# Layer 0 of a two-layer kernel: gate products copied out of PSUM, one Silu pass of 1024 columns at the end of a step, and another order in the first part

**Profile.** How to read it: one execution, slowest core, us unless ns; L and a number is a source line. 1 busy time by engine, 2 the same in 40 slices (tenths; PEclk the granted TensorE clock), 3 DMA queues, 4 the chain that set the end, 5 groups by cost and what they waited for, 6 DMA issues and landing times.

```text
span 1326.8 us, 20476 instructions
## 1 busy us (share of the span) xinstructions
PE 1186.5 (89%) x7000; PEld 957.9 (72%) x7000; DVE 858.7 (65%) x2371; ACT 623.6 (47%) x1521; POOL 626.5 (47%) x480
## 2 busy tenths in 40 slices
PE   4979889888888889992799999999999999999998
PEld 3767666666666667771577888888888888888886
DVE  5875464555545454746586776767767777777677
ACT  3225646455553646532255454454544544544443
POOL 5696653436353443304446354453544536345251
PEclk9989998899998999995899999999999999999999
DMA  5524330214123121005302011020110201102021
GB/s 184 184 93 128 103 121 33 80 48 143 49 80 112 49 80 65 1 9 198 104 14 80 1 43 38 8 72 1 48 33 9 72 1 48 33 13 68 1 80 64
DMA packets 35766, 85.92 MB, mean 65 GB/s; under 512 B 3664, under 2 KB 4304, under 8 KB 35024
## 3 DMA queue, kind: packets, MB, share of 16 engines
q1 hardware_dynamic: 35664, 84.62, 20.0%
HBM read 74.12 MB, written 10.49 MB: 64 GB/s over the span
## 4 chain that ended last, share of the span: by engine, by line
PE 30%; DVE 8%; ACT 5%; POOL 4%; issue 3%; DMA 2%; DVEq 0%; ACTq 0%; POOLq 0%
PE c_gp L143 7%; PE c_gp L145 7%; PE c_gp L144 7%; ACT c_pr L1456 4%; DVE c_cross L1552 3%; PE c_gp L1396 3%; POOL c_w_l L1694 2%; DMA c_w_raw<-in_w 2%; PE c_s_ps L1369 2%; PE c_t_ps L1386 2%; DVE c_p_l L1591 1%; PE c_gp L1400 1%; DVE c_pr L1584 1%; POOL c_q_rot L1704 1%; DVE c_q_rot L1559 1%
## 5 line engine op out<-in xcount | busy, mean ns | idle before, releaser
L143 PE MATMUL c_gp<-xnT_h,c_w_h 128*128 128x512 f32 x384 | 156.0, 406 | 9.2 <-POOL c_w_l L1694 9.2
L145 PE MATMUL c_gp<-xnT_h,c_w_l 128*128 128x512 f32 x384 | 152.7, 398 | 0.0
L144 PE MATMUL c_gp<-xnT_l,c_w_h 128*128 128x512 f32 x384 | 152.7, 398 | 0.0
L874 DVE TENSOR_TENSOR a_pT_l<-a_t_ps,a_pT_h 128x384 f16<-128x384 f32 x128 | 71.2, 556 | 115.3 <-ACT a_pT_h L728 113.0
L1694 POOL TENSOR_TENSOR c_w_l<-c_w_raw,c_w_h 128x512 fp32r<-128x512 f32 x80 | 103.7, 1301 | 71.3 <-ACT c_w_h L1431 71.3
L1456 ACT ACTIVATE c_pr<-c_pr,c_negm 128x128 f32<-128x128 f32 (+1 forms) x256 | 113.0, 443 | 41.5 <-DVE c_negm L1574 41.2
L722 ACT ACTIVATE a_pr<-a_pr,a_negm 128x128 f32<-128x128 f32 (+1 forms) x256 | 98.4, 448 | 70.8 <-DVE a_negm L868 70.7
L1704 POOL TENSOR_TENSOR c_q_rot<-c_q_rot,c_cross 128x512 f32<-128x512 f32 x64 | 82.8, 1294 | 82.2 <-DVE c_q_rot L1559 82.0
L728 ACT CAST a_pT_h<-a_t_ps 128x384 f16<-128x384 f32 x128 | 60.4, 472 | 126.8 <-PE a_t_ps L638 126.8
L1552 DVE TENSOR_TENSOR c_cross<-c_gp,c_sin 64x512 f32<-64x512 f32 x160 | 110.2, 689 | 4.7 <-PE c_gp L145 1.1
L143 PE MATMUL c_gp<-c_w_h,c_oT_h 128*128 128x512 f32 x256 | 105.0, 410 | 8.3 <-DVE c_v_l L1563 8.1
(11 more groups left out here) (181 smaller groups left out, 3266.8 us busy)
## 6 DMA issues: line engine op xcount, KB each, us to landing
c_w_raw<-in_w SPq DMA_DIRECT2D x80, 256.0 KB, 2.7
a_raw_z<-in_gu_z SPq DMA_DIRECT2D x14, 512.0 KB, 3.8
a_raw_s<-in_gu_s SPq DMA_DIRECT2D x14, 512.0 KB, 3.7
a_raw_w<-in_gu_w SPq DMA_DIRECT2D x14, 512.0 KB, 3.8
a_qk<-qk SPq DMA_DIRECT2D x4, 1024.0 KB, 4.8
a_raw_z<-in_dn_z SPq DMA_DIRECT2D x7, 512.0 KB, 3.8
a_raw_s<-in_dn_s SPq DMA_DIRECT2D x7, 512.0 KB, 3.7
a_raw_w<-in_dn_w SPq DMA_DIRECT2D x7, 512.0 KB, 3.8
```

What stands on the lines that cost most here:

```text
L143: pe.matmul(out, lh, rh, start=(k == ks[0]), stop=False)
L144: pe.matmul(out, lh, rl, start=False, stop=False)
L145: last = pe.matmul(out, ll, rh, start=False, stop=(k == ks[-1]))
```

**Old kernel.**

| | before |
|---|---|
| median of 3 runs | 1325.07 us (1323.66 to 1327.75) |
| profiled execution: its own time, its span | 1328.62 us, 1326.8 us |
| mean granted TensorE clock | 0.958 of full speed |
| PE busy in the span | 1186.5 us (89%) |
| DVE, ACT, POOL busy | 858.7 us (65%), 623.6 us (47%), 626.5 us (47%) |
| 0 to 40 us: PE busy | 21.57 us |
| 40 to 80 us: PE busy | 38.41 us |
| 80 to 120 us: PE busy | 30.46 us |
| 160 to 200 us: PE busy | 32.51 us |
| 200 to 500 us: PE busy | 88.75, 85.42, 85.93 us in each 100 us |
| 600 to 1326 us: PE busy | 675.30 us |

**Computes.**

```python
# inputs: x [4,256,512]; layer 0: Wqkv, Wout, q/k LayerNorm weights, group-quantised
# gate, up (512x1792) and down (1792x512); layer 1: wq, wk, wv, wo, weight_real, bias
# layer-0 attention
qkv = jnp.einsum('bsd,ed->bse', hidden_states, Wqkv)
qkv = jnp.clip(qkv, -CLIP_QKV, CLIP_QKV)
q, k, v = jnp.split(qkv, [D_MODEL, 2 * D_MODEL], axis=-1)
q = _layer_norm(q, q_ln_w, q_ln_b)
k = _layer_norm(k, k_ln_w, k_ln_b)
...
scores = jnp.einsum('bqhd,bkhd->bhqk', q, k) * scale     # 32 heads of 16, ALiBi, causal
...
probs = jax.nn.softmax(scores, axis=-1)
out = jnp.einsum('bhqk,bkhd->bqhd', probs, v).reshape(B, S, D_MODEL)
return jnp.einsum('bsd,ed->bse', out, Wout)
...
# layer-0 FFN
gate_proj = dequantize(gate_w, gate_s, gate_z, GROUP_SIZE, dt)   # (w - z) * s
up_proj = dequantize(up_w, up_s, up_z, GROUP_SIZE, dt)
down_proj = dequantize(down_w, down_s, down_z, GROUP_SIZE, dt)
gate = jax.nn.silu(jnp.dot(x, gate_proj))
up = jnp.dot(x, up_proj)
return jnp.dot(gate * up, down_proj)
...
# the whole
xn = _layernorm(x, axis=-1)
s = _L0_attn_ref(xn, ...)
g = _silu(_L0_ffn_ref(xn, ...))
x = x + s * g
xn = _layernorm(x, axis=-1)
s = _L1_attn_ref(xn, ...)      # 32 query heads, 8 key/value heads of 128, RoPE
g = _silu(_L1_ffn_ref(xn, ...))
x = x + s * g
```

**Modification.** In the FFN of layer 0, ACT no longer applies Silu to each gate half (512 columns) straight from PSUM. It copies each half from its PSUM bank to SBUF as soon as its product is complete, which frees the bank, and at the end of the step in which the second half came it makes one Silu pass over all 1024 columns in SBUF. `gated` is now counted once for each gate tile, and the product with the up half waits for the whole pass. The planner no longer keeps the bank of the first gate half until the second is done.

The first part has another order. DVE centres q and k later than it takes their moments, and takes its wait for the LayerNorm weights with it. POOL prepares those weights after the row statistics of tile 4. The staging of the first eight heads moves, on ACT and POOL, from the end of b = 2 to its middle. Dequantisation job 0 moves on POOL from the end of b = 1 to the end of b = 2 and into b = 3 (its subtraction on DVE from b = 0 to b = 1), and job 1 leaves the first part and goes to the first attention steps.

```diff
--- before.py
+++ after.py
@@ -174,9 +174,8 @@
...
             if kind in ("G", "U", "OUT"):
                 opened[piece[:3]] = len(order) - 1
-        elif (kind, c) != ("G", 0):
+        else:
             del opened[piece[:3]]
-            opened.pop(("G", a, 0), None)
         pe[at[0]][at[1]].append(piece)
@@ -186,8 +185,7 @@
...
 
     def put_other(at, piece):
-        while piece[3] == 0 and any(kind in ("G", "U") and len(order) - k >= GB - (kind == "G" and c == 0 and ("G", a, 1) not in opened)
-                                    for (kind, a, c), k in opened.items()):
+        while piece[3] == 0 and any(kind in ("G", "U") and len(order) - k >= GB for (kind, a, c), k in opened.items()):
             put_ffn(at)
@@ -229,12 +227,12 @@
...
     events = {}
     used = set()
-    previous = 3
+    previous = -1
     for j, (kind, n) in enumerate(jobs):
-        if j < 2:
+        if j < 1:
             continue
         if kind == "gu":
-            free = at["U", n - 2, 1][-1] + 1
+            free = at["U", n - 2, 1][-1] + 1 if n >= 2 else 0
             need = at["G", n, 0][0]
@@ -323,7 +321,8 @@
...
         rw_loaded, rz_loaded, rs_loaded = (sem("b_" + n) for n in ("rw_loaded", "rz_loaded", "rs_loaded"))
         subbed, deq_hi, deq, deq_lo = (sem("b_" + n) for n in ("subbed", "deq_hi", "deq", "deq_lo"))
-        gated, h_full, h_hi, h_lo, added = (sem("b_" + n) for n in ("gated", "h_full", "h_hi", "h_lo", "added"))
+        gate_copied, gated, h_full, h_hi, h_lo, added = (
+            sem("b_" + n) for n in ("gate_copied", "gated", "h_full", "h_hi", "h_lo", "added"))
         ln = LayerNorm(sem, "0", (lambda t: xr[:, t % XB, :], st, mv, ve, rs, mhalf, xn, s_ps, xnT_h, xnT_l, ident))
@@ -354,7 +353,7 @@
...
             if kind == "P":
                 return clipped, 3 * SK * (a // SK) + SK * c + a % SK + 1
-            return {"G": (gated, NHALF * a + c + 1), "U": (h_full, NHALF * a + c + 1), "D": (added, NT * a + c + 1),
+            return {"G": (gate_copied, NHALF * a + c + 1), "U": (h_full, NHALF * a + c + 1), "D": (added, NT * a + c + 1),
                     "Q": (qT_done, a + 1), "K": (kT_done, a + 1), "OT": (oT_lo, a + 1),
@@ -500,12 +499,10 @@
...
             load_qk(0)
             store_qk(1)
+            store_qk(2)
+            store_qk(3)
             load_raw_zs(1)
             load_raw_w(1)
-            store_qk(2)
-            store_qk(3)
-            load_raw_zs(2)
-            load_raw_w(2)
             for s, slot in enumerate(PLAN):
@@ -727,14 +724,18 @@
...
                 act.copy(pT_h[:, i % 2, e, :], t_ps[:, 0:3 * P]).then_inc(pT_hi, 1)
 
-            def silu(it, half):
+            def gate_out(it, half):
                 n = NHALF * it + half
...
                 else:
                     act.wait_ge(v_lo, NT)
-                act.activation(act_v[:, half, :], held(("G", it, half)), ACT.Silu).then_inc(gated, 1)
+                act.copy(act_v[:, half, :], held(("G", it, half))).then_inc(gate_copied, 1)
+
+            def silu(it):
+                act.wait_ge(gate_copied, NHALF * (it + 1))
+                act.activation(act_v[:, :, :], act_v[:, :, :], ACT.Silu).then_inc(gated, 1)
 
@@ -769,6 +770,10 @@
...
                     weight_hi(12)
                     weight_hi(13)
+                if b == 2:
+                    for j in range(SK):
+                        for c in range(2):
+                            stage_hi(0, j, c)
                 if b == B - 1:
@@ -782,11 +787,7 @@
...
                     weight_hi(14)
                     weight_hi(15)
-                if b == 2:
-                    for j in range(SK):
-                        for c in range(2):
-                            stage_hi(0, j, c)
-            late = []
+            late, ready = [], []
             for s in range(NS + 3):
@@ -801,9 +802,10 @@
...
                     for use in done[s][p]:
                         kind, a, c = use
-                        if kind == "G" and c == 1:
-                            silu(a, 0)
-                            silu(a, 1)
+                        if kind == "G":
+                            gate_out(a, c)
+                            if c == 1:
+                                ready.append(a)
                         elif kind == "U":
@@ -813,6 +815,9 @@
...
                         stage_hi(s // 4 + 1, p, 0)
                         stage_hi(s // 4 + 1, p, 1)
+                for it in ready:
+                    silu(it)
+                ready = []
 
@@ -836,7 +841,10 @@
...
                 dve.wait_ge(qk_moments, n + 1)
                 dve.tensor_scalar(qk_ve[:, m:m + 1], qk_mv[:, m, 1:2], EPS, None, ALU.add).then_inc(qk_shift, 1)
-                if n == 0:
+
+            def centre(b, c, j):
+                m, x = 2 * c + j, (qf, kf)[c][:, j, :]
+                if b == 0 and c == 0 and j == 0:
                     dve.wait_ge(lnw_ready, 2)
@@ -887,7 +895,7 @@
...
                 v = act_v[:, half, :]
                 gp_in(dve, use)
-                dve.wait_ge(gated, NHALF * it + half + 1)
+                dve.wait_ge(gated, it + 1)
                 dve.tensor_tensor(v, held(use), v, ALU.mult).then_inc(h_full, 1)
@@ -930,6 +938,8 @@
...
                 clip(b, 0, 0)
                 moments(b, 0, 0)
+                if b:
+                    centre(b, 0, 0)
                 if more:
@@ -940,16 +950,22 @@
...
                     weight_lo(8)
                     weight_lo(9)
+                    ln.dve_norm(dve, t)
+                    centre(b, 0, 0)
+                centre(b, 0, 1)
                 if more:
-                    ln.dve_norm(dve, t)
+                    if b:
+                        ln.dve_norm(dve, t)
                     stats(t + 1)
...
                 clip(b, 1, 0)
                 moments(b, 1, 0)
+                centre(b, 1, 0)
                 clip(b, 1, 1)
                 moments(b, 1, 1)
+                centre(b, 1, 1)
                 if more:
@@ -959,10 +975,8 @@
...
                 if more:
                     ln.dve_lo(dve, t + 1)
-                if b == 0:
+                if b == 1:
                     dequant_sub(dve, 0)
-                if b == 2:
-                    dequant_sub(dve, 1)
             dve.wait_ge(rel_loaded, 16)
@@ -1031,14 +1045,14 @@
...
             for n in range(5, 8):
                 weight_lo(n)
+            rstd(0, 0, 0)
+            ln.pool_rstd(pool, 4)
             pool.wait_ge(const_loaded, 32)
             for m in range(2):
                 pool.tensor_tensor(lnw[:, m, :], lnw[:, m, :], inv_slope[:, :], ALU.mult).then_inc(lnw_ready, 1)
-            rstd(0, 0, 0)
+            rstd(0, 0, 1)
             for n in range(10, 12):
                 weight_lo(n)
-            ln.pool_rstd(pool, 4)
-            rstd(0, 0, 1)
             bias(0, 0, 0)
@@ -1053,9 +1067,6 @@
...
                 if more:
                     ln.pool_rstd(pool, (b + 2) * SK)
-                if b == 3:
-                    dequant(pool, "mulh", 1)
-                    dequant(pool, "mul", 1)
                 rstd(b, 0, 1)
@@ -1064,8 +1075,12 @@
...
                     weight_lo(12)
                     weight_lo(13)
+                if b == 2:
+                    for j in range(SK):
+                        for c in range(2):
+                            stage_lo(0, j, c)
                 if b == 3:
-                    dequant(pool, "lo", 1)
+                    dequant(pool, "mul", 0)
                 rstd(b, 1, 0)
@@ -1073,13 +1088,10 @@
...
                     weight_lo(14)
                     weight_lo(15)
+                if b == 2:
                     dequant(pool, "mulh", 0)
-                    dequant(pool, "mul", 0)
+                if b == 3:
                     dequant(pool, "lo", 0)
-                if b == 2:
-                    for j in range(SK):
-                        for c in range(2):
-                            stage_lo(0, j, c)
             late, later = [], []
```

**Estimate beforehand.** The prediction took PE to bound layer 0, idle in places while waiting for work other engines do in order. Its terms, -3 - 0.5 - 4 + 2.5 = -5 us, gave 1320 us, range 1311 to 1329.

**After the run.** Run time went up by 0.56%.

The changed kernel takes 1332.56 us (median of 17 runs, 1329.16 to 1339.55) against 1325.97 us of the kernel before on the same chip: ratio 1.0056, 95% interval 1.0038 to 1.0073. It is slower, by 0.56% or some 7.4 us (the medians lie 6.6 us apart). The profiled execution took 1339.55 us with a span of 1337.8 us; that is 7 us above its own median, and the one shown of before, 1328.62 us, is 3 us above its median. So single traces say where time goes, and only the timed ratios say how much. One execution of the kernel with the gate copies and the late pass alone took 3941.90 us, three times the others, and is in no ratio.

What follows compares the result with a forecast made beforehand.

Steps and rivals of the forecast that it cites:

- The new order of the first part, jobs included: First part and moved dequantisation jobs: net -3 us for staging ahead of job 0, and -0.5 us for centring.
- what job 1 costs in the steps: Stagings of steps 1 and 2: three POOL operations of about 2.5 us and a load DVE waits for, about 2 us more.
- the end of PE's wait for the staged heads: First part, at 91.79 us: staging ahead of job 0 removes nearly all of PE's 6.73 us wait, -6.5 us.
- the centring: First part, DVE: centring that waited for LayerNorm weights gains little, as the next operation waits for x, -0.5 us.
- the late end of job 0: Job 0 ends at the end of POOL's list, so the first gate product waits some 1.5 us.
- the staging that no longer stands behind the Silu table load: Attention steps: staging and first split leave the queue behind Silu and its load; part of PE's 10.0 us wait goes, -4 us.
- the late pass on the loop through the turned tile: Attention steps: copy, load and pass stand before the second split on the `t_ps` loop, some 0.2 us each of 14, +2.5 us.
- The strongest way to slower: Each of 14 late passes delays the split by 0.6 us copy and 0.6 us Silu: +17 against -7.5 us, 1334 us; slower 0.17.

**Why the prediction was wrong.**

The prediction was 1320 us, 5 us faster, and the change is 0.56% slower, outside the range.

**The main cause.** The dequantisation of job 1, moved out of the first part into the first attention steps, is what makes the kernel slower. With job 1 alone moved the kernel before goes from 1325.4 to 1331.6 us (ratio 1.0046, 1.0030 to 1.0062), 6.1 us. With jobs 0 and 1 both put back where they were, the changed kernel falls from ratio 1.0056 to 1.0007: the rest of the change together leaves the time as it was, since the gate part's gain of 4.0 us is used up by some 4.9 us for the new order of staging and centring. In the changed kernel's trace the attention starts 1.7 us earlier than before and is 13.1 us later five steps on.

**The steps that failed.** The new order of the first part, jobs included, was to gain 3.5 us and cost 8.1 us when it was run without the gate part (ratio 1.0061, 1.0046 to 1.0075). Two terms of it were mis-sized: what job 1 costs in the steps, given as 2 us and measured as 6.1 us, and what the end of PE's wait for the staged heads gives. The latter and its neighbours (-6.5 us for that wait, -0.5 us for the centring, +1.5 us for the late end of job 0) come to -5.5 us; the measured 8.1 us less the 6.1 us of job 1 leaves some 2 us on the slower side, an estimate from two ratios that is not clear of zero but is clear of -5.5 us.

**What comes back in the first steps.** The prediction gave 1.5 us for the first gate product's wait for job 0 and 2 us for job 1. The first wait was 3.24 us. For the second, steps 0 to 5 took 45.9 us instead of 31.1 us, 14.8 us in all, and 7.3 us of it is there with job 1 alone moved (38.4 us). The prediction counted job 1 as three POOL operations among the stagings, with a load for which DVE waits. It did not follow the chain: POOL's last operation of a job frees the buffer, then the load of the next job runs, then DVE subtracts, in order and ahead of the splits that PE waits for, and then POOL works again. In the kernel before, DVE waited 1.92 us for the first load within the steps. With the chain one job longer it waited 3.64 us for the load of job 1 and 7.86 us for that of job 3, and PE 5.09 us for the split behind the latter. To put that one subtraction three places later took its wait away, and the kernel took 1337.0 us, ratio 1.0087 (1.0063 to 1.0111), no faster than without that edit. So that wait by itself was not the price; that the slack of the whole chain is, fits this and the longer waits, but is argued and not tried.

**The clock.** The prediction had no term for it. Over the same 194 matmul records from step 0 to step 5 PE's granted clock was 0.81 instead of 0.95, and PE was busy for 33.9 us instead of 28.3 us; so 5.5 us of the 14.8 us are slower matmuls and 9.3 us waits.

**The first part: one wait gone, others in its place.** The prediction took 6.5 us for the wait of PE for the staged heads, which was 6.73 us, and said that staging ahead of job 0 removes it. It did, and PE still began the attention only 1.7 us earlier. PE came to its turn of the last tile of x 2.2 us late (64.17 instead of 62.00 us), and from there to the attention it gained 3.9 us (40.16 instead of 44.05 us). A wait of 3.30 us for DVE had appeared 4 us further on: the split of v on DVE took 2.70 us instead of 0.69 us, started 0.19 us after POOL had begun the first operation of job 0, and the clipping of q that frees PE's bank stood behind it. So 2.0 us of the 3.30 us are that split. After the wait PE ran for some 3 us at the 1.2 GHz level, matmuls of 0.63 us instead of 0.40 us, about as long as before behind the 6.73 us. With the jobs in their old places the same reordering of staging and centring gained nothing either: the 6.73 us became 3.08 + 2.00 us of waits for banks, and against the kernel with the gate copies and the late pass alone (ratio 0.9970) it cost 0.37% (ratio 1.0007). The wait read in the profile hid others behind it. For the 2.70 us the Trainium skill has a rule that fits: by "SBUF — State Buffer" (section "SBUF: two separate sides") a VectorE operation with two SBUF inputs and a GpSimd operation share a pair of ports, and the one that starts first has them until it ends. By that rule, the trace agrees: the DVE row ends at 90.75 us, 0.55 us after POOL's.

**The centring.** The prediction gave 0.5 us and said that DVE would next wait for a tile of x. That was right in kind: the 6.50 us wait for the LayerNorm weights became a wait of 9.56 us for the load of x, and PE's wait behind it went from 7.59 to 7.04 us. But it was no gain: PE began after it at 35.23 instead of 34.62 us, and its way from there to its turn of the last tile of x took 28.9 to 29.0 us in the three traces with the new order and late jobs and 30.1 us with the jobs put back, against 27.4 us in the three with the old order.

**The gate part (copies out of PSUM and one late Silu pass) was right in direction.** The prediction had -4 us for the staging that no longer stands behind the Silu table load and +2.5 us for the late pass on the loop through the turned tile, -1.5 us together. Alone it measured 0.9970 (0.9954 to 0.9986), 4.0 us faster than before. PE's wait for the staging fell from 10.0 to 6.9 us and the one for the split went from 29.8 to 28.8 us, so the second term wasn't there: ACT has time for the copies (16.3 us in 14 gate tiles) and the pass. The prediction left out the banks: PE's waits for one that ACT's Silu holds fell from 4.2 to 0.5 us, and those for one that the product with the up half holds rose from 5.0 to 7.3 us. The strongest way to slower that the prediction named, 17 us by the late pass, gave nearly the time that was measured (1334 us) and was the wrong cause.

**What stays open.** The gate part and the new order add up to 0.9970 x 1.0061 = 1.0031, and together they measure 1.0056 (1.0038 to 1.0073). The intervals cover the gap, so that the two parts hamper each other isn't shown. What the late end of job 0 costs by itself, apart from the staging order, wasn't run, nor was the centring alone.

**What to carry to other kernels.**

Before work is moved out of a prologue into a pipelined loop, follow the whole chain that it lengthens (load, subtract, multiply, release of the buffer, next load) against the places where each engine does it in order; here the removal of its longest single wait left the kernel no faster. When a long wait is to be removed, list what would release the engine next: here a wait of 6.7 us hid others of 3 to 5 us. Of two changes bundled into one, measure each alone: the gate part gave 4 us here and was lost under 8 us of the other.

**What the runs showed of the hardware.**

A VectorE tensor_tensor of 128x512 with both inputs in SBUF took 2.70 and 2.68 us, instead of 0.69 us, in the two places where a POOL tensor_tensor of 1024 columns had begun 0.19 and 0.21 us before it, and ended 0.55 us after that operation. The DVE subtraction of 1024 columns with both inputs in SBUF took 1.22 us alone and 2.22 us in the changed kernel's first part, where a pair of POOL tensor_tensor of 512 columns had begun 0.16 us before it.

The same 194 matmul records took PE 28.3 us busy at a granted clock of 0.95 and 33.9 us at 0.81, in stretches in which PE stood idle for 2.8 and 12.1 us.

A switch of ACT's function cost 1.28 us for the table load; the load began 0.02 us after the operation before it had ended, and the Silu pass 0.02 us after the load. By the Trainium skill, "ScalarE: Activation LUTs" (section "What ACT_TABLE_LOAD costs"), a switch costs some 1283 ns for the load and some 1380 ns of draining, 2.66 us in all. The load's time agrees with the trace, the drain does not show in these rows, and the measurement decides.
